# A graph layer with a mixture of experts: VectorE's gather loop of two groups, and the order of a node tile's tick

### What does this kernel compute?

```python
deg_out = clip(segment_sum(ones, src, N), 1.0)
deg_in = clip(segment_sum(ones, dst, N), 1.0)
h = feats * rsqrt(deg_out)[:, None]                 # feats: 6250 x 256
m = segment_sum(h[src], dst, N) * rsqrt(deg_in)[:, None]   # 200,000 edges
x = m @ W_gc + b_gc + feats @ W_res + b_res
...
logits = x @ Wg + bg                                # 64 experts
vals, idx = top_k(logits, 2)                        # gates = softmax(vals)
# each token is put into its experts' lists (slot = expert * 1024 + rank),
# goes through gelu(x w1 + b1) w2 + b2 there, and comes back times its gate
y = x + core
# batch norm of y over the nodes, then layer norm of feats + that
```

### What does the change do?

On VectorE the loop over groups has two groups in its body, in place of six; TensorE raises `group_mm` by two at the start, so that the first groups need no case of their own. In a group with a second tile, VectorE makes the second tile's one-hot rows first, then the next group's rows (`later`), and only then waits for the second tile's product. In a tick, ScalarE copies `xS` at once and `mS` after the group's sum (`acc_added`), where it waited for the tile's degree before, and it copies the transposed tile (`tS`) ahead of the transposed result (`ytS`). TensorE's tick no longer waits for the degree, and its order is slots, transposes of the tile, places, where it was places, slots, transposes.

```diff
@@ -581,21 +581,22 @@
                     act.wait_ge(gath[q], it * (16 * CPG))
                 act.activation(ring_idx[:, q, :], srcT[:, bass.ds((it * RING + q) * CPG, CPG)], ACT.Copy).then_inc(idx_ready, 1)
 
-            def tick(i, behind):
+            def tick(i, behind, sums=GROUPS):
                 if i is not None:
+                    act.activation(xS[:, :], xs[:, bass.ds(i, 1), :], ACT.Copy)
+                    act.wait_ge(acc_added, sums)
+                    act.activation(mS[:, :], acc[:, bass.ds(i, 1), 0:D], ACT.Copy).then_inc(nd_in, 1)
                     act.wait_ge(nd_deg, i + 1)
-                    act.activation(mS[:, :], acc[:, bass.ds(i, 1), 0:D], ACT.Copy)
-                    act.activation(xS[:, :], xs[:, bass.ds(i, 1), :], ACT.Copy).then_inc(nd_in, 1)
                     act.activation(tmp[:, bass.ds(i, 1)], deg[:, bass.ds(i, 1)], ACT.Sqrt).then_inc(nd_sqrt, 1)
+
+                if i is not None:
+                    act.wait_ge(nd_tr, i + 1)
+                    act.activation(tS[:, :, :], banks[3][:, :], ACT.Copy).then_inc(nd_t, 1)
 
                 def transposed_y(t):
                     act.wait_ge(nd_ytr, t + 1)
                     act.activation(ytS[:, :, :], banks[5][:, 0:D], ACT.Copy).then_inc(nd_yt, 1)
                 behind(1, transposed_y)
-                if i is not None:
-                    act.wait_ge(nd_tr, i + 1)
-                    act.activation(tS[:, :, :], banks[3][:, :], ACT.Copy).then_inc(nd_t, 1)
-
                 def keep_y(t):
                     act.wait_ge(nd_y, t + 1)
                     act.dma_start(nodes[bass.ds(t * P, P), :], yS[:, :]).then_inc(nd_stored, 16)
@@ -613,6 +614,9 @@
                     act.drain()
                     act.activation(r, s, ACT.Identity, scale=r).then_inc(nd_root, 1)
 
+            def group_ticks(g):
+                ticks_of_group(act, group_code(act, g), lambda i, behind: tick(i, behind, g + 1))
+
             LEAD = RING
             for q in range(LEAD):
                 indices(0, q, True)
@@ -622,13 +626,13 @@
                 for q in range(RING):
                     ahead = q + LEAD
                     indices(it + ahead // RING, ahead % RING, first and ahead < RING)
-                    ticks_of_group(act, group_code(act, it * RING + q), tick)
+                    group_ticks(it * RING + q)
             step(0, True)
             with act.Fori(1, STEPS - 1) as it:
                 step(it, False)
             it = STEPS - 1
             for q in range(LASTQ):
-                ticks_of_group(act, group_code(act, it * RING + q), tick)
+                group_ticks(it * RING + q)
             last_ticks(act, tick)
 
 
@@ -827,31 +831,42 @@
 
             def one_hots(it, q, first=False):
 
-                g = it * RING + q
-                if not (first and q < HOTS):
-                    dve.wait_ge(group_mm, it * RING + (q - HOTS + 1))
-                dve.tensor_scalar(dstq[:, q % HOTS, :], dstT[:, bass.ds(g * CPG, CPG)], neg_base[:, bass.ds(g, 1)], None, ALU.add)
+                g = it * HOTS + q
+                if not first:
+                    dve.wait_ge(group_mm, g + 1)
+                dve.tensor_scalar(dstq[:, q, :], dstT[:, bass.ds(g * CPG, CPG)], neg_base[:, bass.ds(g, 1)], None, ALU.add)
                 dve.drain()
-                dve.tensor_tensor(hot[q % HOTS], iota_ps.unsqueeze(1).to_broadcast([P, CPG, P]),
-                                  dstq[:, q % HOTS, :].unsqueeze(2).to_broadcast([P, CPG, P]), ALU.is_equal).then_inc(hot_ready, 1)
-
-            def extras(g, c):
+                dve.tensor_tensor(hot[q], iota_ps.unsqueeze(1).to_broadcast([P, CPG, P]),
+                                  dstq[:, q, :].unsqueeze(2).to_broadcast([P, CPG, P]), ALU.is_equal).then_inc(hot_ready, 1)
+
+            def extras(g, c, later):
 
                 first_tile, last_tile = field(dve, c, 0), field(dve, c, 1)
+
+                def rows_of(t):
+                    dve.drain()
+                    dve.tensor_scalar(dstx[:, :], dstT[:, bass.ds(g * CPG, CPG)], neg_tile[:, bass.ds(t, 1)], None, ALU.add)
+                    dve.drain()
+                    dve.tensor_tensor(hotx[:, :, :], iota_ps.unsqueeze(1).to_broadcast([P, CPG, P]),
+                                      dstx[:, :].unsqueeze(2).to_broadcast([P, CPG, P]), ALU.is_equal).then_inc(hotx_ready, 1)
+
+                def sum_of(t):
+                    dve.reg_add(extra, extra, 1)
+                    n = dve.snap(extra, min_val=1, max_val=GROUPS * NT)
+                    dve.wait_ge(groupx_mm, n)
+                    dve.tensor_tensor(acc[:, bass.ds(t, 1), :], acc[:, bass.ds(t, 1), :], banks[2][:, 0:D + 1], ALU.add)
                 with dve.If(last_tile > first_tile):
-                    with dve.Fori(first_tile + 1, last_tile + 1) as tile:
-                        t = a_tile(tile)
-                        dve.reg_add(extra, extra, 1)
-                        n = dve.snap(extra, min_val=1, max_val=GROUPS * NT)
-                        dve.drain()
-                        dve.tensor_scalar(dstx[:, :], dstT[:, bass.ds(g * CPG, CPG)], neg_tile[:, bass.ds(t, 1)], None, ALU.add)
-                        dve.drain()
-                        dve.tensor_tensor(hotx[:, :, :], iota_ps.unsqueeze(1).to_broadcast([P, CPG, P]),
-                                          dstx[:, :].unsqueeze(2).to_broadcast([P, CPG, P]), ALU.is_equal).then_inc(hotx_ready, 1)
-                        dve.drain()
-                        dve.wait_ge(groupx_mm, n)
-                        dve.tensor_tensor(acc[:, bass.ds(t, 1), :], acc[:, bass.ds(t, 1), :],
-                                          banks[2][:, 0:D + 1], ALU.add)
+                    second = a_tile(first_tile + 1)
+                    rows_of(second)
+                    later()
+                    sum_of(second)
+                    with dve.If(last_tile > first_tile + 1):
+                        with dve.Fori(first_tile + 2, last_tile + 1) as tile:
+                            t = a_tile(tile)
+                            rows_of(t)
+                            sum_of(t)
+                with dve.Else():
+                    later()
                 return first_tile
 
             def tick(i, behind):
@@ -931,24 +946,25 @@
             dve.sem_inc(nd_pick, DEPTH)
             dve.sem_inc(nd_sel, DEPTH)
 
-            def step(it, first, final=False):
-                for q in range(LASTQ if final else RING):
-                    g = it * RING + q
-                    if q + 1 < (LASTQ if final else RING):
-                        one_hots(it, q + 1, first)
-                    elif not final:
-                        one_hots(it + 1, 0)
+            def pair(it, final=False):
+                for q in range(HOTS):
+                    g = it * HOTS + q
+
+                    def later(q=q):
+                        if q + 1 < HOTS:
+                            one_hots(it, q + 1)
+                        elif not final:
+                            one_hots(it + 1, 0)
                     c = group_code(dve, g)
-                    first_tile = extras(g, c)
-                    dve.drain()
-                    dve.wait_ge(group_mm, g + 1)
+                    first_tile = extras(g, c, later)
+                    dve.drain()
+                    dve.wait_ge(group_mm, g + (1 + HOTS))
                     dve.tensor_tensor(acc[:, bass.ds(first_tile, 1), :], acc[:, bass.ds(first_tile, 1), :],
-                                      banks[q % 2][:, 0:D + 1], ALU.add).then_inc(acc_added, 1)
+                                      banks[q][:, 0:D + 1], ALU.add).then_inc(acc_added, 1)
                     ticks_of_group(dve, c, tick)
-            step(0, True)
-            with dve.Fori(1, STEPS - 1) as it:
-                step(it, False)
-            step(STEPS - 1, False, True)
+            with dve.Fori(0, GROUPS // HOTS - 1) as it:
+                pair(it)
+            pair(GROUPS // HOTS - 1, True)
             last_ticks(dve, tick)
 
 
@@ -1157,16 +1173,6 @@
                 last.then_inc(done, 1)
 
             def tick(i, behind):
-                if i is not None:
-                    pe.wait_ge(nd_deg, i + 1)
-
-                def places(t):
-
-                    pe.wait_ge(nd_pick, t + (DEPTH + 1))
-                    pe.matmul(banks[2][:, 5 * EX:6 * EX], tri[:, :], picked[:, :], start=True, stop=False)
-                    pe.matmul(banks[2][:, 5 * EX:6 * EX], ones_b[:, :], taken[:, :], start=False, stop=True).then_inc(nd_rank, 1)
-                behind(2, places)
-
                 def slots(t):
 
                     pe.wait_ge(nd_sel, t + (DEPTH + 1))
@@ -1184,6 +1190,13 @@
                                             ident[:, :])
                     last.then_inc(nd_tr, 1)
 
+                def places(t):
+
+                    pe.wait_ge(nd_pick, t + (DEPTH + 1))
+                    pe.matmul(banks[2][:, 5 * EX:6 * EX], tri[:, :], picked[:, :], start=True, stop=False)
```

(4 more changed lines are left out.)

### Where does the old version spend its time?

One profiled execution on the slowest core, in us unless ns is written; L12 is line 12 of the kernel. 1 busy time (PEld: TensorE's weight loads), 2 busy tenths in 40 slices (PEclk: granted clock), 3 DMA queues, 4 the chain that ended last, 5 costly groups with the idle time before them and its releaser, 6 DMA issues.

```text
span 2945.7 us, 44174 instructions
## 1 busy us (share of the span) xinstructions
PE 2071.2 (70%) x10250; PEld 1711.2 (58%) x10251; DVE 1234.2 (42%) x3115; ACT 410.9 (14%) x1358; POOL 1890.4 (64%) x1970
## 2 busy tenths in 40 slices
PE   8956555666656666666667777767766899999660
PEld 7944444454444555555556566556555788889650
DVE  8971121122223423444445455545563322222367
ACT  3010000000000000001001111111112223323113
POOL 0017777777777777777777777777735767777500
PEclk6556868778888878888888899989997999999885
DMA  8033333333333333333333333333324556656532
GB/s 297 0 102 106 106 106 106 105 107 108 108 107 107 110 108 109 109 109 110 109 108 111 111 109 112 111 110 112 111 60 130 173 163 204 197 194 203 189 104 87
DMA packets 205085, 362.81 MB, mean 123 GB/s; under 512 B 43080, under 2 KB 125814, under 8 KB 204814
## 3 DMA queue, kind: packets, MB, share of 16 engines
q0 software_dynamic: 93648, 230.69, 26.9%
q1 hardware_dynamic: 104058, 123.31, 13.0%
q10 hardware_dynamic: 7108, 6.43, 0.6%
HBM read 327.91 MB, written 57.52 MB: 131 GB/s over the span
## 4 chain that ended last, share of the span: by engine, by line
POOL 40%; PE 25%; issue 19%; DVE 7%; DMA 4%; DVEq 3%; ACT 1%; PEld 1%; POOLq 1%; ACTq 0%; SPq 0%; PEldq 0%
POOL ring L460 20%; POOL stage L460 18%; PE bank L1276 6%; PE bank L1270 6%; PE bank L1156 5%; PE bank L1136 3%; PE bank L1197 2%; PE bank L1261 1%; DMA ring<-nodes,slots 1%; DMA stage<-y 1%; PE bank L1176 1%; DVE stage L749 1%; POOL y L495 1%; DVE acc L1054 1%; PEld bank L1345 1%
## 5 line engine op out<-in xcount | busy, mean ns | idle before, releaser
L460 POOL DMA_INDIRECT ring<-table,ring_idx x792 | 751.4, 949 | 242.1 <-issue 239.9
L460 POOL DMA_INDIRECT stage<-table,ring_idx x771 | 731.3, 949 | 234.9 <-issue 232.9
L1156 PE MATMUL bank<-ring,hot 128*128 128x257 f32 x1056 | 306.9, 454 | 159.9 <-DMA ring<-table,ring_idx 145.1
L1156 PE MATMUL bank<-stage 128*128 128x257 f32 x1030 | 304.2, 460 | 138.8 <-DMA stage<-table,ring_idx 130.7
L1156 PEld LDWEIGHTS bank<-ring,hot 128*128 128x128 f32 x1056 | 238.6, 232 | 222.0 <-issue 142.8
L1156 PEld LDWEIGHTS bank<-stage 128*128 128x128 f32 x1030 | 236.1, 235 | 201.3 <-issue 127.3
L945 DVE TENSOR_TENSOR acc<-acc,bank 128x257 f32 x196 | 82.9, 423 | 567.5 <-PE bank L1156 529.2
L1156 PE MATMUL bank<-ring,stage 128*128 128x257 f32 x528 | 167.8, 487 | 109.2 <-DMA ring<-table,ring_idx 82.7
L1270 PEld LDWEIGHTS bank<-ring,stage 128*128 128x128 f32 x1984 | 235.0, 195 | 10.1 <-issue 3.9
L1270 PE MATMUL bank<-ring,stage 128*128 128x128 f32 x1984 | 238.1, 279 | 2.5 <-DVE ring L1001 1.1
L495 POOL DMA_INDIRECT y<-ring,slots x192 | 195.5, 1018 | 65.9 <-issue 47.6
(11 more groups left out here) (230 smaller groups left out, 2564.0 us busy)
## 6 DMA issues: line engine op xcount, KB each, us to landing
stage<-in_L_gnn_w_dram SPq DMA_DIRECT2D x128, 512.0 KB, 4.0
ring<-table,ring_idx POOLq DMA_INDIRECT x792, 2.8
y<-zeros SPq DMA_DIRECT2D x49, 256.0 KB, 2.2
stage<-y SPq DMA_DIRECT2D x14, 896.0 KB, 7.1
stage<-table,ring_idx POOLq DMA_INDIRECT x771
stage<-in_L_gnn_b_dram SPq DMA_DIRECT2D x64, 128.0 KB
nodes<-yS ACTq DMA_DIRECT2D x49, 128.0 KB
xs<-in_x_dram SPq DMA_DIRECT2D x1, 6144.0 KB
```

The source lines that it names most:

```text
L460: pool.indirect_dma_start(out=ring(q)[:, j, 0:D], out_offset=None, in_=table[:, :], in_offset=bass.IndirectOffsetOnAxis(ap=ring_idx[:, q, ...
L1156: last = pe.matmul(bank[:, 0:D + 1], hots[:, j, :], ring(q)[:, j, :], start=j == 0, stop=j == n - 1)
```

### How fast was the old version?

| what | us |
|---|---|
| median of three runs (2939.39 to 2951.2) | 2941.7 |
| the profiled execution: its own time | 2947.52 |
| its span in the trace | 2945.7 |
| busy: TensorE matmul | 2071.2 (70%) |
| busy: GpSimd | 1890.4 (64%) |
| busy: VectorE | 1234.2 (42%) |
| busy: ScalarE | 410.9 (14%) |

### What was expected?

GpSimd's indirect gathers were taken to bound the gather stage; its end, falling from 23.6 to about 9.5 us, was to give 14 us and the last tick 0.5 us, for 2,927.5 us, between 2,919 and 2,940.

### What happened to the run time?

The kernel needs nearly the same time, 0.16% less.

| | before | after |
|---|---|---|
| median of 22 runs, us | 2942.49 (2933.43 to 2951.2) | 2938.05 (2934.16 to 2942.39) |
| span of the profiled execution, us | 2945.7 | 2935.8 |
| GpSimd's wait from its last gather to the last sum, us | 23.6 | 20.3 |

The ratio is 0.9984, 95% interval 0.9978 to 0.9991: 4.7 us less, where 14.5 us were forecast.

A forecast was written before the change was run, and what follows sets the result against it.

The forecast's parts named there:

- GpSimd's gathers bound the stage, and only its end pays: Gather stage, some 1,950 us: GpSimd's gathers set 20.1 us per two groups; only the 23.6 us after the last gather can shrink.
- Second tile's rows first saves about 2 us for two groups: VectorE near the gather stage's end: the second tile's multiplication no longer waits for its one-hot rows, about 2 us per two groups.
- The earlier copy and transposes save 0.5 to 2 us of a tick: Node tile's tick on ScalarE and TensorE, where the projection began 4.6 us after the degree: 0.5 to 2 us saved.
- The consumers fall under GpSimd's pace, 9.5 us stay of the 23.6: Gather stage's end: no backlog left; rest of a tick (5 us), last full group's multiplication (3.7 us) and the short one remain.
- A short loop's turn might cost 3.3 us each time: VectorE's loop, turning every two groups: 3 us over GpSimd's pace, near 2,952 us; slower by over 0.5% given 0.08.

### Why was the prediction right in direction and wrong in size?

The measured 2938.05 us lie inside the range of 2,919 to 2,940 that was given, and a change within 0.5% had been called the likeliest (0.50); but the 14.5 us at the centre are three times the 4.7 measured.

Main cause of the measured outcome: the kernel gained only 4.7 us (ratio 0.9984) because VectorE's new loop makes the next group's one-hot rows behind the load of the group's code (the word that says which tiles the group holds) and the branch on it. Near the end of the gather stage a node tile's tick comes every second group, and the rows of the group behind the tick (the odd group below) now begin 1.70 us after it, where in two pairs of groups out of three they had directly followed it; TensorE, done sooner thanks to the new tick, waits 3.2 us for them, its granted clock falls to half for a part of the multiplication behind the wait (0.68 in the mean), and that takes 5.3 in place of 3.7 us. Two groups so take 21.5 us (21.2 before) against GpSimd's 20.0, and the backlog of sums behind the gathers, which the change was to clear, stays: 20.3 us from the last gather to the last sum, 23.6 before. With the next group's rows put back ahead of the code and of the second tile's rows, all else as changed, that wait was 10.4 us and the ratio 0.9942; with the code's load alone moved a group ahead, 14.0 us and 0.9952; with TensorE merely kept busy in its wait, the gap left as it was, 12.3 us and 0.9926. It takes both parts of the change: the new loop on the old ticks had the same gap and no loss by it is shown (17.4 us, ratio 0.9985, interval 0.997 to 1.0001), since TensorE's slower tick left a wait of 2.1 to 2.4 us, behind which four of the last five full odd multiplications ran at 3.75 us.

Point by point:

- "GpSimd's gathers bound the stage, and only its end pays" was right. GpSimd waited 1.5 us in all for VectorE's sums in the stage after the change, and behind the first expert gather the two profiles agree within 0.2 us.
- "Second tile's rows first saves about 2 us for two groups" was the step that failed, and with it the conclusion that two groups fall under GpSimd's pace. It saved the wait for those rows, 0.6 to 1.1 us, and in the ordinary pair it cost 1.65 us in another place that the sum left out: the diff moves the next group's rows behind the code load and the branch, in every group, also in those without a second tile. The ordinary pair went from 19.5 to 21.2 us. In the kernel before, the same load and fields ran beside the making of those rows (the load began at 2148.06 us, while VectorE was making the rows, 1.2 us from 2147.96). The timeline of before showed the rows directly behind the tick, and the diff showed the call moved; the two were not put together.
- "The earlier copy and transposes save 0.5 to 2 us of a tick" was about right. The projection came 1.45 us earlier after the degree in an ordinary tick (1.77 in place of 3.22), and 2.85 us in one of the slow kind (4.62, with the granted clock at 0.63), which the prediction had taken for the usual. VectorE's part of the tick, on which the next rows hang, shrank from about 8.1 us in ordinary ticks to 7.5. With the new tick alone, on the old VectorE loop, the ratio was 0.9942 and the wait for the last sum 14.1 us: this is the part that gains, about 17 us (10 to 24 by its interval, 0.992 to 0.9965), and adding the loop to it gave most of it back. Of the 17 us, the profiles show 9.5 in that wait and 4.7 in gathers of 946 in place of 949 ns, which the runs don't trace to the tick.
- "The consumers fall under GpSimd's pace, 9.5 us stay of the 23.6" did not come about in the change, but 10.4 us is what stayed once the next rows stood ahead of the code, where two groups took 20.1 us. The mechanism of the sum was right, its condition was not met; and it was met there without the 2 us of the second tile's rows, which that run gives up.
- A cost that was not in the sum at all is the clock. A faster tick makes TensorE wait longer for rows that don't come sooner, and the wait is paid twice. The kernel before paid it too, in single pairs: 5.43 us for the odd multiplication behind a wait of 3.71 us at the loop's turn, and slow ticks; the change pays it in every pair. Loading the code a group ahead cut the gap to 1.01 us and the wait to 2.3 to 2.7 us, but the multiplication stayed at 5.3 to 5.4 us, and the ratio was 0.9952.
- "A short loop's turn might cost 3.3 us each time" did not happen: with the next rows ahead of the code, the gap at the turn was 0.54 us in all. The longest time that VectorE stood before a group's rows without a releaser between 300 and 2,150 us of the span fell from 5.0 us to 2.0 in the change, and to 0.8 with the rows ahead of the code. That the gap of 3.29 us in every third pair goes was a saving for which the sum had no term. The instruction queue's packets fell from 250 to 32. The Trainium skill, "Runtime: NRT & Kernel Launch" (Instruction fetch mechanics), says that a taken branch whose target is no longer held forces a fetch; that the short loop fetches less agrees with it.

Open is the split of the remaining few microseconds. In the change's own pair of profiles the stage's end gave 4.5 us, in agreement with the 4.7 measured over 22 runs; a second comparison of the same two kernels gave 0.9973, 8 us, with a wait of 21.4 us at the stage's end. The gathers' 3 ns could be the rest, and the runs don't tell; the stretch behind the first expert gather, which the change doesn't touch, varies by 5.6 us over the eight profiles.

### What carries over to other kernels?

Before an operation is put ahead on one engine, list what moves behind it, and ask for each whether another engine waits for it at that moment: a register load, its fields and a branch cost nothing under a wait and 1.7 us ahead of work that another engine needs. When one engine's part of a shared chain is made faster, look for the engine that closes the loop; if it stays, the fast one only waits longer, and on TensorE the wait can cost a second time through the clock. If such a wait can't be removed, harmless multiplications in it can be worth more than the reordering: here 9.1 us in the wait at the stage's end, and 14.2 us in the median.

### What was not expected of the hardware?

- Idle multiplications made the kernel faster. Six multiplications of 128 x 240 (2.7 us) in TensorE's wait of 3.2 us took the kernel from 2938.89 to 2924.7 us (four executions). The multiplication behind them ran at the full clock, 3.6 to 3.75 us in place of 5.3 to 5.4, and the wait at the stage's end fell by 9.1 us; the rest of the gain is not explained.
- The length of TensorE's wait alone didn't decide whether its clock fell: with VectorE's new loop on the old ticks, waits of 2.12 to 2.42 us left it full four times, and with the rows ahead of the code and the new ticks, waits of 1.92 to 2.11 us brought it down four times (0.68 in the mean of each). What TensorE did ahead of the wait differs, and the runs don't take that apart.
- GpSimd's gathers had a median of 946 ns in four of the eight profiles and 949 ns in the other four, nearly evenly over the whole stage; over 1,563 gathers that is 4.7 us. It followed neither the length of VectorE's loop (946 with the loop of six and the new ticks, 949 in the kernel before) nor the new ticks (949 with them in two kernels). The change had 946 both times. Whether it belongs to a program or to an execution stays open.
- A loop of two groups in place of six cut the instruction queue from 2.05 MB to 0.26 MB, and no difference in time is shown for that loop alone (ratio 0.9985, interval 0.997 to 1.0001).
